# Router logits with the turned rows stationary and eight weight columns moving

**Trace summary.** How to read it: one execution, slowest core, us unless ns; L and a number is a source line. 1 busy time by engine, 2 the same in 40 slices (tenths; PEclk the granted TensorE clock), 3 DMA queues, 4 the chain that set the end, 5 groups by cost and what they waited for, 6 DMA issues and landing times.

```text
span 3017.0 us, 42352 instructions
## 1 busy us (share of the span) xinstructions
PE 2735.8 (91%) x16911; PEld 2222.2 (74%) x16911; DVE 1578.1 (52%) x2922; ACT 869.1 (29%) x1602; POOL 619.5 (21%) x764
## 2 busy tenths in 40 slices
PE   7999966688699948999999999999999999999990
PEld 5777756555456636898898898898888888888880
DVE  4566648544535576445445446346346346346356
ACT  3334423355522303122222122122122123123115
POOL 2111100000010023232232232232232232232112
PEclk9999988899889988999999999999999999999995
DMA  5000004511303414223223223224224224223146
GB/s 183 1 1 1 1 1 72 88 30 31 76 8 126 168 42 131 53 48 88 53 46 92 49 46 95 46 46 101 40 46 102 39 46 102 39 46 102 25 126 230
DMA packets 289883, 200.88 MB, mean 67 GB/s; under 512 B 156360, under 2 KB 223768, under 8 KB 289688
## 3 DMA queue, kind: packets, MB, share of 16 engines
q1 hardware_dynamic: 265637, 155.25, 18.3%
q0 software_dynamic: 21568, 41.97, 7.9%
q10 hardware_dynamic: 2483, 0.95, 0.2%
HBM read 143.04 MB, written 55.05 MB: 66 GB/s over the span
## 4 chain that ended last, share of the span: by engine, by line
PE 49%; DVE 6%; ACT 3%; issue 3%; DMA 1%; SPq 0%; POOL 0%; ACTq 0%; DVEq 0%; POOLq 0%
PE e_p_h L2075 8%; PE e_p_h L2077 8%; PE e_p_y L2092 8%; PE e_p_y L2094 8%; PE e_p_y L2093 8%; PE e_p_h L2076 8%; DVE e_w_tr L1918 1%; DVE e_w_l L1924 1%; DVE e_w_l L1925 1%; ACT e_hid L1868 1%; ACT e_w_h L1846 1%; DVE e_hid_h L1947 1%; ACT e_p_y L1898 1%; ACT e_p_y L1891 1%; DVE e_rows_tr L1931 1%
## 5 line engine op out<-in xcount | busy, mean ns | idle before, releaser
L2075 PE MATMUL e_p_h<-e_rows_h,e_w_h 128*128 128x384 f32 (+1 forms) x1536 | 546.0, 355 | 5.6 <-DVE e_rows_l L2043 4.1
L2077 PE MATMUL e_p_h<-e_rows_h,e_w_l 128*128 128x384 f32 (+1 forms) x1536 | 547.0, 356 | 0.0
L2076 PE MATMUL e_p_h<-e_rows_l,e_w_h 128*128 128x384 f32 (+1 forms) x1536 | 544.1, 354 | 0.0
L1947 DVE CAST e_hid_h<-e_hid 128x384 fp32r<-128x384 f32 (+1 forms) x384 | 148.9, 388 | 749.2 <-PE e_p_y L2094 547.2
L2092 PE MATMUL e_p_y<-e_w_h,e_hid_h 128*128 128x512 f32 x1280 | 506.6, 396 | 0.0
L2093 PE MATMUL e_p_y<-e_w_l,e_hid_h 128*128 128x512 f32 x1280 | 505.1, 395 | 0.0
L2094 PE MATMUL e_p_y<-e_w_h,e_hid_l 128*128 128x512 f32 x1280 | 505.1, 395 | 0.0
L1783 POOL DMA_INDIRECT e_got<-normed_rows,e_index x304 | 312.4, 1028 | 82.0 <-issue 77.5
L2075 PEld LDWEIGHTS e_p_h<-e_rows_h,e_w_h 128*128 128x128 f32 x1536 | 289.2, 188 | 41.5 <-issue 4.5
L1868 ACT ACTIVATE e_hid<-e_p_h,e_b_rest 128x384 f32<-128x384 f32 x256 | 147.4, 576 | 588.2 <-PE e_p_h L2077 487.4
L2076 PEld LDWEIGHTS e_p_h<-e_rows_l,e_w_h 128*128 128x128 f32 x1536 | 289.0, 188 | 31.3
(11 more groups left out here) (295 smaller groups left out, 3604.9 us busy)
## 6 DMA issues: line engine op xcount, KB each, us to landing
e_w_raw<-in_L_ffn_fc_w SPq DMA_DIRECT2D x512, 64.0 KB
e_w_raw<-in_L_ffn_fc_w SPq DMA_DIRECT2D x128, 256.0 KB
x_resident<-in_x SPq DMA_DIRECT2D x8, 1024.0 KB, 12.3
f_w<-in_L_ffn_W SPq DMA_DIRECT2D x32, 256.0 KB, 4.1
s_w<-in_L_ffn_W SPq DMA_DIRECT2D x128, 64.0 KB, 2.2
x_rows<-x_resident SPq DMA_DIRECT2D x8, 1024.0 KB, 4.3
normed_rows<-c_area SPq DMA_DIRECT2D x8, 1024.0 KB, 4.4
sum_rows<-c_area SPq DMA_DIRECT2D x8, 1024.0 KB, 6.7
```

What stands on the lines that cost most here:

```text
L1947: nc.vector.tensor_copy(hid_h[:, bank, 0:w], hid[:, 0:w]).then_inc(s_hh, 1)
L2075: mm(o, hi, rows_h[:, b, cols], start=b == 0, stop=False)
L2076: mm(o, hi, rows_l[:, b, cols], start=False, stop=False)
L2077: last = mm(o, lo, rows_h[:, b, cols], start=False, stop=b == DC - 1)
```

**Starting point.**

| what | value |
|---|---|
| measured, median of 3 runs | 3016.25 us (3014.13 to 3021.82) |
| profiled execution, its own time | 3018.67 us |
| its span | 3017.0 us |
| busy TensorE / its weight loads | 2735.8 us (91%) / 2222.2 us (74%) |
| busy VectorE / ScalarE / GpSimd | 1578.1 (52%) / 869.1 (29%) / 619.5 us (21%) |
| TensorE busy in 995 to 1010 us | 14.66 of 15.00 us, granted clock 0.95 |
| TensorE busy in 1055 to 1070 us | 11.57 of 15.00 us, granted clock 1.00 |

**Task.**

```python
x = x + jnp.tanh(g_xattn[1]) * _L1_xattn_ref(_layernorm(x), ctx_768, ...)   # third block
h = _layernorm(x)                                  # what the fourth block gets
# _L1_ffn_ref, E = 8 experts, wg is 512 x 8
x = hidden_states.reshape(N, D)                    # N = 4096, D = 512
scores = jax.nn.softmax(x @ wg, axis=-1)           # x @ wg: the router logits
gates, idx = jax.lax.top_k(scores, 2)
...                                                # places, capacity, experts, weighted sum
```

**Change tried.** The turned rows `rxn_t`, 128 tokens at a time, become the stationary operand, and the weights, now kept with eight columns, move. Each of the four token tiles takes four products accumulated over the chunks, written straight to tokens by experts. The four products of 512 columns, their eviction and the four turns go, with their two semaphores, `lg_t` and the zero-padding on GpSimd. On TensorE the new `logits` stands where `by_expert` stood; on ScalarE `score_out` comes right after the copy of the turned probabilities.

```diff
-        wg = rb("wg", [P, DC, P])
+        wg = rb("wg", [P, DC, E])
...
-        p_lt, p_lg = ps("p_lt", [P, S]), ps("p_lg", [P, TPB, P])
+        p_lg = ps("p_lg", [P, TPB, E])
...
-            sp.dma_start(wg[:, :, 0:E], a["L1_ffn_wg"].rearrange("(c p) e -> p c e", p=P)).then_inc(s_wg, 16)
+            sp.dma_start(wg[:], a["L1_ffn_wg"].rearrange("(c p) e -> p c e", p=P)).then_inc(s_wg, 16)
...
-            nc.gpsimd.memset(wg[:], 0.0).then_inc(s_c, 1)
-            nc.gpsimd.memset(no_rows[:], 0.0).then_inc(s_c, 1)
+            nc.gpsimd.memset(no_rows[:], 0.0).then_inc(s_c, 2)
...
-            def by_expert_out(b):
-                act.wait_ge(s_lt, b + 1)
-                copy(lg_t[:, b % 2, :], p_lt[:], s_lte)
...
-                copy(score[:, b * TPB:(b + 1) * TPB, :], p_lg[:, :, 0:E], s_lge)
+                copy(score[:, b * TPB:(b + 1) * TPB, :], p_lg[:], s_lge)
...
-                if b >= 2:
-                    by_expert_out(b - 2)
                 act.wait_ge(s_pt, b + 1)
                 copy(prob_t, p_pt[:], s_pte)
+                if b >= 2:
+                    score_out(b - 2)
                 if b >= 1:
                     normed_out(b - 1)
-                if b >= 2:
-                    score_out(b - 2)
-            by_expert_out(B - 2)
             score_out(B - 2)
             normed_out(B - 1)
-            by_expert_out(B - 1)
             score_out(B - 1)
...
-            def by_expert(b):
+            def logits(b):
                 pe.wait_ge(s_ev, r_turn(b) + DC)
-                if b:
-                    pe.wait_ge(s_lte, b)
-                for c in range(DC):
-                    last = mm(p_lt[:], wg[:, c, :], rxn_t[:, c, :], start=c == 0, stop=c == DC - 1)
-                last.then_inc(s_lt, 1)
-
-            def logits(b):
-                pe.wait_ge(s_lte, b + 1)
                 if b:
                     pe.wait_ge(s_lge, b)
                 for t in range(TPB):
-                    last = nc.tensor.transpose(p_lg[:, t, :], lg_t[:, b % 2, t * P:(t + 1) * P], k.ident[:])
+                    for c in range(DC):
+                        last = mm(p_lg[:, t, :], rxn_t[:, c, t * P:(t + 1) * P], wg[:, c, :], start=c == 0, stop=c == DC - 1)
                 last.then_inc(s_lg, 1)
...
                 if b >= 2:
-                    by_expert(b - 2)
+                    logits(b - 2)
                 turn_probabilities(b)
                 if b >= 1:
                     turn_normed(b - 1)
                 attend(b)
-                if b >= 2:
-                    logits(b - 2)
                 if b + 1 < B:
                     sim(b + 1)
-            by_expert(B - 2)
             logits(B - 2)
             turn_normed(B - 1)
-            by_expert(B - 1)
             logits(B - 1)
```

More of the change, by code:

```diff
@@ L1075, in attention_and_router @@
         x1_t, prob_t = part_of(0, DC, S), part_of(2048, S, rows=M)
-        prob, rxn_t, lg_t = part_of(2560, TPB, M), part_of(2880, DC, S), part_of(4928, 2, S)
+        prob, rxn_t = part_of(2560, TPB, M), part_of(2880, DC, S)
         rxn = part_of(7680, 2 * TPB, D)
@@ L1125, in attention_and_router @@
         s_stored, s_spare = [rsem("stored0"), rsem("stored1")], rsem("spare_stored")
-        s_lt, s_lte, s_lg, s_lge = rsem("by_expert"), rsem("by_expert_copied"), rsem("logits"), rsem("logits_copied")
+        s_lg, s_lge = rsem("logits"), rsem("logits_copied")
         s_c, s_iota = rsem("constants"), rsem("iota")
```

**After the run.** Run time stayed within half a per cent, up by 0.49%.

Measured: 3031.51 us (3026.3 to 3034.19, four runs) against 3015.85 us for the kernel before in the same runs: +15.7 us, ratio 1.0049, 95% interval 1.0032 to 1.0067. Slower, and outside the range of 3010 to 3022 us. One execution of a later kernel, the one with ScalarE's old order, took 5438 us, a slow run, and is left out of that kernel's numbers.

A forecast was written before the change was run, and what follows sets the result against it. TensorE was taken to bound the kernel; per batch 3.88 us removed against 3.84 to 4.2 us added, -0.2 to +1.9 us in the loop, 0.7 to 0.9 us off the end, about zero in sum: 3016 us, range 3010 to 3022.

The forecast's parts named there:

- The sum: Whole program: the forecast's terms added up to between -1.2 and +1.2 us, likeliest about zero, of 3016 us.
- the columns fall 64-fold: New products on TensorE: columns fall 64-fold while TensorE time stays, -0.04 to +0.3 us a batch.
- the rows that gave the price: Profile rows of single-column products with the same stationary size, starting every 0.11 us, 3.4 us over 31 steps.
- The pace of the short products: TensorE, per batch: 32 records at 0.12 us, set by the load, 3.84 us, at most 4.2, replacing 3.88 us.
- The end of the stage: Last batch, all in series, 5.08 us before: 0.9 us less, or 0.7 us less at the slower pace.
- the batch before the last: Its new products lie in slack, since TensorE there waits for VectorE's rows.
- ScalarE and waits: ScalarE loses a 0.60 us eviction per batch, off the path; the score eviction ahead of four others about evens out.
- The named other side: Short products pay load and columns in series, 0.19 us a record, 2.3 us more a batch, 3033 us; slower: 0.06.

**Why the prediction was wrong.**

**The main cause.** The kernel became 15.7 us slower mainly because sixteen products that move eight columns each took TensorE's granted clock down in the attention stage. In the six batches inside the loop the clock was 0.85 on average in place of 0.93, and a batch took 20.2 us in place of 19.1. With the same sixteen products moving 128 columns each (the eight weight columns read sixteen times over), and the rest of the work the same, the clock was 0.94, a batch 18.6 us, and the kernel 3018.6 us. That is 6.1 us over the kernel before in the same runs, with an interval of -0.3 to +9.6 us that just takes in zero; the change as made had been 15.7 us over it, 9.7 to 20.2 us.

One trace alone would not show this. With the kernel before changed only after the loop, the same loop took 110.0 us at a clock of 0.98, where it had taken 114.6 us at 0.93. But the two kernels with eight columns lie above both, at 121.0 and 121.9 us and 0.85, and the one with 128 columns between them, at 111.6 us. The mean clock of the whole program, known for every timed run, agrees: 0.940 to 0.948 with eight columns (eleven runs), 0.947 to 0.956 with 128 (ten runs), 0.948 to 0.958 for the kernel before (the 23 runs beside most experiments).

**Where the step failed.** The sum took the granted clock for given: it priced 32 new records at the start-to-start time seen at full clock, 3.84 us a batch and at most 4.2 us, and let all other work of the batch keep its time. Both failed. The clock has two levels in these traces, 1.00 and 0.50 of full speed (2.4 and 1.2 GHz). In the six batches inside the loop the short products took 3.49, 4.70, 5.13, 3.49, 4.68 and 5.97 us from start to start, 4.58 us on average, as in four of them the clock fell while they ran. In the loop as a whole they took 27.5 us in place of 24.2 us for the long products and their turns, short waits included. The turned probabilities and turned rows behind them took 24.1 in place of 16.8 us, `attend` 22.6 in place of 21.8 us, and the scores and turns ahead of them 46.8 in place of 51.9 us, as there the clock had been low in the kernel before. The balance is the 6.4 us by which the loop grew. The clock fell during or behind all six groups of short products in the changed kernel, and in three of the six batches of the kernel before, where 3.44 us of 512-column records stood between the turns. It was also at 0.50 where the loop of the changed kernel starts, ahead of any short product; so it was in the kernel with 128 columns, which this start does not set apart.

The sum also said that the columns fall 64-fold. That is the fall of one record, from 512 to 8; a batch moved 256 columns in place of 4096, a 16th. It was priced at nothing; its effect on the clock was the term left out.

A sign of it stood in the rows that gave the price. The one-column products started every 0.11 us for 32 records, and the forecast noted that the next 24 of that line are slower: they took 3.5 us, 0.14 us each. TensorE was busy throughout, and the clock fell on the way. These are the two stretches in the kernel before (columns: stretch and its length; busy us and instructions of TensorE, its loads, VectorE, ScalarE and GpSimd; granted clock; DMA share; GB/s):

```profile
855.50:859.80 4.30, 4.30 (x36) 3.82 (x34) 0.31 (x5) 0.60 (x1) 1.01 (x1) 1.00 0.00 0
859.80:863.20 3.40, 3.40 (x26) 3.40 (x25) 0.00 (x0) 0.00 (x0) 0.00 (x0) 0.78 0.02 5
```

**The pace of the short products: right at full clock only.** Measured there: 3.49 us, 0.109 us each, against an estimate of 0.12 us, and less than the 3.88 us of the long products and turns that they replace. That the moved columns do not set this pace was right too: 128 of them took 0.112 us a record. That the weight load sets it was not tested. The turned probabilities have a shorter load, 148 ns in the kernel before against 192 ns, and also start every 0.11 us (0.44 us for four).

The section "LDWEIGHTS (loading the stationary operand)" of the Trainium skill's page "TensorE: Matmul & The Clock Gate" says that a load's time goes by the columns of the stationary operand and not by its rows. The trace agrees for the products: 128 columns load in 192 ns (median) with 128 rows, and in 189 ns with the 77 rows of `attend`. It does not for the turns, which load in 140 ns with 128 columns and 148 ns with 77, and there the measurement decides.

**The end of the stage: wrong in sign.** The last batch's products, eviction, turns and eviction took 5.08 us in series, and the forecast took 0.7 to 0.9 us off (by its own terms, 3.84 and 0.2 us, the larger gain is 1.0 us). Measured: 4.88 us, from 1073.30 to 1078.18, 0.2 us less, as the products ran partly at half clock; with the new form used at the end alone it was 7.0 us. Over the whole end, from the last turned probabilities on, 2.9 us were lost, most of them in turns at half clock. That the short products of the batch before the last lie in slack held: TensorE waited 3.55 us for VectorE's rows behind them.

**ScalarE and waits: right.** The removed eviction gave nothing that can be seen and the moved one cost nothing. With the small score eviction put back behind the four bank evictions the kernel took 3029.5 us, as the changed one. TensorE's idle time in the loop fell from 3.3 to 2.4 us.

**The named other side.** Its time, 3033 us, came close by chance. Its mechanism, load and columns one after the other at 0.19 us a record, is not there: the record takes 0.109 us at full clock. About the same number of us came from the clock, which no term of the prediction held, and the chance of 0.06 for slower rested on that wrong mechanism.

**How far the traces carry.** From the first turned probabilities to the end of the span the kernel before takes 2095.8 us and the changed one 2107.1 us (3017.0 - 921.2 and 3024.6 - 917.5), and the changed kernel with ScalarE's old order 2107.7 us; the kernel with 128 moved columns takes 2094.6 us. So 11 to 13 us of the loss lie there. Of the 11.3 us between the first two, 6.4 lie in the loop, 2.9 in the end of the stage and 2.0 behind it, and these last were not explained. The other 3 to 4 us of the 15.7, and the 6.1 us that 128 columns leave in the medians though not in that trace, were not located; the work ahead of the change ended anywhere from 907 to 922 us in the profiled executions, so one trace of each kernel can't settle a few us.

Why a batch with few moved columns loses the clock in one execution and keeps it in another also stays open. With only 128 of the 512 columns left in the long products and no short ones, the clock of the loop was 0.95; with eight short records a batch in place of 32 it was 0.88. TensorE was idle there for 7.6 and 6.5 us, so columns are not the only thing that differed.

The same page of the Trainium skill, in "Why this matters for your kernels", names idle gaps between bursts of matmuls as what takes the clock down. In this kernel the clock fell in stretches with hardly a gap (in one group of short products TensorE was busy for 5.13 of 5.13 us at a mean clock of 0.67), so here the measurement decides: the columns moved have to be watched too, as the comparison of eight and 128 columns shows.

**What to carry to other kernels.**

Before swapping a few long products for many short ones, look at the granted clock around them, not only at the start-to-start time: here products that are 0.4 us a batch quicker at full clock made the batch 1.1 us slower. Where short products start no faster for having fewer columns, extra moved columns are nearly free (0.109 against 0.112 us a record for 8 and 128 columns), and here moving them kept the clock up for what followed. If some records of a line are slower than the ones that give the price, look at the clock there before leaving them out. Compare a stage in two traces by its batch period and mean clock, and look at a second execution of the same code first: one loop here went at 18.3 and at 19.1 us a batch. TensorE's busy share, 97% before and 98% after, tells nothing of it.

**What the runs showed that was not expected.**

- TensorE's granted clock fell from 1.00 to 0.50 with the engine busy and nothing waited for; with 16 times the moved columns in the same products the mean of the loop was 0.94 in place of 0.85, at the same number of records.
- An f32 record with a fresh 128x128 load takes the same time with 8 and with 128 moved columns (0.109 and 0.112 us), though one with 77 in the score products starts every 0.12 to 0.13 us. Why that one is slower was not looked into.
- Work added can cost less than its time: 27.5 us of long products raised the excess over the kernel before by 14.2 us, from 15.7 to 29.9 us (16.4 us in the traces, from the first turned probabilities on).
- Work taken out can return less: with three quarters of the columns gone from the long products (by an estimate from their 3.44 us a batch, about 20 us at full clock) the kernel gained 10.6 us. In the loop TensorE's idle time grew by 4.3 us.
